# A tower over embedding tables: ten resident tables instead of nine, and another order for the last two phases

## The chip, the cores and the metric

The kernel runs on one core of a Trainium2 chip. The core has a TensorE (PE in the profile), a VectorE (DVE), a ScalarE (ACT), a GpSimd (POOL) and a SyncE (SP), each with its own stream of instructions, and 16 DMA engines that all of them share. The metric is the device time of one execution in microseconds, the median of several runs.

## The reference

For 2048 samples, 26 embedding rows of 128 values are looked up (one from each table, by `ids`), and together with the dense row they make 27 features. The dot products of all 351 pairs of features and the dense row go through a perceptron of three layers.

```
e = jnp.stack([tbl_0[ids[:, 0]], ..., tbl_25[ids[:, 25]]], axis=1)
combined = jnp.concatenate([dense[:, None, :], e], axis=1)        # 27 x 128 a sample
interactions = jnp.einsum('bfd,bgd->bfg', combined, combined)
z = interactions[:, iu, ju]                                       # the 351 pairs above the diagonal
h = jnp.concatenate([z, dense], axis=1)                           # 479
h = jnp.maximum(h @ W_top1 + b_top1, 0.0)                         # 512
h = jnp.maximum(h @ W_top2 + b_top2, 0.0)                         # 256
y = h @ W_top3
```

## The kernel before

The samples are cut into 16 tiles of 128, and two tiles make a pair (0 to 7). Everything is staged by pairs. For a pair these kinds of work are done:

- **pick** (v, k): features of a small table that lies in SBUF. VectorE makes a one-hot matrix from the ids (line 579, eight instructions, four for each half), and TensorE multiplies the table, split into a high and a low part, with it (line 373, 16 matmuls); ScalarE moves the result from PSUM into `xt` (line 497). There are `OH` = 9 such tables for every pair; for pairs 0 and 1 there are three more, which lie where the weights of layer 1 and the interactions `z` come to lie later. A step with two picks in a row has them back to back on TensorE, and there is one one-hot buffer with two halves.
- **turn** (v, tl, j): features of the other tables. GpSimd gathers rows by an indirect DMA (line 353, 128 rows at a time, 17 gathers a tile, 14 for pairs 0 and 1) into one of five slots, TensorE transposes a group of three or four (line 387), and ScalarE moves it (line 508).
- **dots** (u, k), k from 0 to 7: the 27 x 27 products of 32 samples, one sample a matmul (line 406, listed as 64 instructions a step), into four PSUM banks in turn; ScalarE moves the even steps (line 519), VectorE the odd ones (line 597) into `zs`. Four steps make a tile.
- Then SP stores the tile's `z` to DRAM with four DMAs (line 279), and when all have landed loads it back in another shape with four (lines 300 and 303). For each tile SP takes these eight in order: store, load, next tile.
- **split** (u): VectorE cuts the loaded `z` into a high and a low part (lines 617 to 625, four instructions).
- **mlp1**, **mlp2**, **weigh** and **mlp3** (u): the three layers (lines 427, 440, 633 and 448), their results moved by ScalarE; SP stores y once mlp3 has been moved (line 308, `store_y`).

A list of such works, `program`, is written once, and every engine takes from it, in order, the kinds that it serves. `phase(u)` lays the dots of pair u beside the picks and turns of pair u + 1 in eight steps, with `split(u - 1)` in step 4, `mlp1(u - 1)` behind step 5 and `mlp2(u - 1)` in step 6. In the last two phases (u = 6 and 7) there are no perceptrons: phase 7 is only the eight steps of dots of pair 7, and behind it `last_perceptrons` puts those of pairs 5, 6 and 7 in a row. SP stores the last three y at its very end.

Of the kernel before, what the change touches and what calls it, by code (L numbers as in the profile page):

```python
# [5 lines left out]
F32 = mybir.dt.float32  # L6
# [6 lines left out]
P = 128  # L13
# [3 lines left out]
OH = 9  # L17
EXTRA = 3
EXTRA_OF = [3, 3]
# [64 lines left out]
def phase(u, pairs):  # L84

    v = u + 1
    more = v < pairs
    works = [("dense", v)] if more else []
    picks = picks_of(v) if more else []
    turns = [("turn", v, tl, j) for tl in range(TPP) for j in range(len(groups_of(v)))] if more else []  # L90
    if 2 <= u < pairs - 1:
        works.append(("weigh", u - 2))
    for k in range(STEPS):
        works += [("pick", v, picks[n]) for n in shared(len(picks), STEPS, k)]
        if k == 1 and 2 <= u < pairs - 1:
            works.append(("mlp3", u - 2))
        if k == H and u:
            works.append(("split", u - 1))
        if k == H + 2 and 0 < u < pairs - 2:
            works.append(("mlp2", u - 1))  # L100
        now = [turns[n] for n in shared(len(turns), STEPS, k)]
        works += now[:1] + [("dots", u, k)] + now[1:]
        if k == H + 1 and 0 < u < pairs - 2:
            works.append(("mlp1", u - 1))
# [7 lines left out]
def last_perceptrons(pairs):  # L112
    u = pairs - 1
    return [("mlp1", u - 2), ("mlp2", u - 2), ("weigh", u - 2), ("mlp1", u - 1), ("mlp3", u - 2), ("mlp2", u - 1),
            ("split", u), ("weigh", u - 1), ("mlp1", u), ("mlp3", u - 1), ("mlp2", u), ("weigh", u), ("mlp3", u)]


def dlrm_tower(nc, dense, dense_cols, ids, ids_rows, ids_rows_extra, gathered, picked, w1_pairs, w1_dense, b1, w2, b2, w3, z_dram,
# [17 lines left out]
    for u in range(NP):  # L136
        program += phase(u, NP)
    program += last_perceptrons(NP)


# [16 lines left out]
    with ExitStack() as ctx:  # L157
# [13 lines left out]

        with nc.sbuf_tensor("arrived", [P, OH + EXTRA, TD], F32) as arrived:
            pass
# [11 lines left out]
        zs = sb("zs", [P, 2, NF, Q])  # L185
        w2_sb = sb("w2_sb", [P, M1, N2])
# [18 lines left out]
        assert (KT + 1) * N1 == 2 * TD and (KT + 1) * CW == TD and EARLY * EXTRA <= M1 + M2 and EXTRA == 3  # L205
# [6 lines left out]
        high.append(zt_hi[0:VP].rearrange("p k n -> p (k n)"))  # L212
        low.append(zt_lo[0:VP].rearrange("p k n -> p (k n)"))
# [36 lines left out]
        zt_loaded = [sem(f"zt_loaded{i}") for i in range(TPP)]  # L250
        zt_high_ready = sem("zt_high_ready")
# [5 lines left out]
        y_stored = [sem(f"y_stored{i}") for i in range(2)]  # L257

# [6 lines left out]
        def _(sp):  # L265
# [5 lines left out]
            def store_z(t):  # L271
# [6 lines left out]
                for s in range(S):  # L278
                    sp.dma_start(zd[t % 2, 0:NF * ROW, s].rearrange("(f g) q -> f g q", f=NF),
                                 zs[COLS * s:COLS * s + NF, t % 2, 0:ROW, :])\  # L280
                        .then_inc(z_stored[t % 2], 16)

            def load_z(t):

                u, tl = divmod(t, TPP)
                if u == 0 and tl == 0:

                    sp.wait_ge(tp_ready, place["pick", EARLY - 1, OH + 2] + 1)
                elif tl == 0 and u == NP - 2:
# [5 lines left out]
                lines = zd[t % 2].rearrange("r s q -> r (s q)")
                for k in range(KT):
                    n = min(FPK, ROW - FPK * k)
                    first = FPK * k * NF + 1
                    rows = lines[first:first + n * NF].rearrange("(f g) b -> f g b", f=n)[:, 0:NK]
                    sp.dma_start(zt[u][0:n * NK, k, tl * P:(tl + 1) * P], rows).then_inc(zt_loaded[tl], 16)  # L300
                n = ROW - FPK * (KT - 1)
                rows = lines[ROW * ROW + ROW - NK:ROW * ROW + ROW]
                sp.dma_start(zt[u][n * NK:(n + 1) * NK, KT - 1, tl * P:(tl + 1) * P], rows).then_inc(zt_loaded[tl], 16)
# [17 lines left out]
            for t in range(TILES - TPP):  # L321
# [391 lines left out]
```

## Time and profile before

| | |
|---|---|
| median of 3 runs | 394.57 us (393.04 to 398.04) |
| the profiled execution's own time | 394.54 us |
| its span | 392.7 us |
| TensorE busy | 335.8 us (86%), 6132 matmuls |
| GpSimd busy | 252.6 us (64%) |
| VectorE busy | 247.0 us (63%) |
| ScalarE busy | 144.6 us (37%) |
| mean granted TensorE clock | 0.969 of full speed |

A busy share is a mean over stages that have different limits, and matmuls overlap each other, so a busy TensorE is not one at its peak. The time outside the span, 1.8 us here, lies before the first and behind the last instruction that the profile holds.

### The profile page before, as it was taken

To read this page: it belongs to the slowest core of one execution; us is meant where nothing else is said; L and a number is where in the kernel's file an instruction comes from. 1 tells how busy PE (TensorE), PEld (TensorE's weight loads), DVE (VectorE), ACT (ScalarE), POOL (GpSimd) and SP (SyncE) were. 2 spreads that over 40 slices of the span, in tenths; PEclk is the share of its full clock that TensorE was granted. 3 is DMA by queue.
4 is the path that set the end of the run, shared out by engine and by line. 5 is a ranking of instruction groups with operands and counts; after the bars stand their busy time and mean duration, and the time that the engine had idled before them with its cause. 6 is when DMAs were issued, how large, how long until landed. Compare 5 with 4: busy or idle time off the path is not lost.

```text
span 392.7 us, 14096 instructions
## 1 busy us (share of the span) xinstructions
PE 335.8 (86%) x6132; PEld 303.6 (77%) x6132; DVE 247.0 (63%) x719; ACT 144.6 (37%) x265; POOL 252.6 (64%) x268
## 2 busy tenths in 40 slices
PE   0676779986999999999969999799979999937996
PEld 0665668875989888888959888788979888837984
DVE  3799997877774588448762588258852879502120
ACT  2446443324443354334422344235423434311232
POOL 4777777775677777777777777777777777500000
PEclk9999999998999999999998999999989999975999
DMA  8999515262535363536252355335352444233300
GB/s 244 295 287 279 164 52 155 60 170 60 133 90 141 84 145 86 145 86 146 75 153 73 97 131 136 81 85 147 80 148 73 126 102 85 68 58 58 57 0 1
DMA packets 67985, 45.73 MB, mean 116 GB/s; under 512 B 52193, under 2 KB 59481, under 8 KB 67924
## 3 DMA queue, kind: packets, MB, share of 16 engines
q1 hardware_dynamic: 55716, 16.29, 19.2%
q0 software_dynamic: 8320, 17.06, 16.1%
q10 hardware_dynamic: 3888, 11.49, 9.3%
q8 instruction: 48, 0.79, 0.9%
q14 instruction: 13, 0.11, 0.1%
HBM read 39.05 MB, written 5.76 MB: 114 GB/s over the span
## 4 chain that ended last, share of the span: by engine, by line
PE 44%; POOL 27%; issue 14%; DVE 10%; DMA 3%; ACT 2%; ACTq 0%; DVEq 0%
POOL x L353 27%; PE ps_t L373 19%; DVE onehot L579 9%; PE ps_m L427 8%; PE ps_g L406 8%; PE ps_m L440 5%; PE ps_t L387 4%; DMA ids_b<-in_ids_rows 2%; DMA x<-in_tbl,idx 1%; ACT xt L497 1%; PE ps_m L448 1%; DVE table_lo L587 1%; ACT w_hi L524 0%; ACT table_hi L481 0%; DVE w_lo L606 0%
## 5 line engine op out<-in xcount | busy, mean ns | idle before, releaser
L353 POOL DMA_INDIRECT x<-in_tbl,idx x260 | 251.8, 968 | 87.3 <-issue 77.8
L579 DVE TENSOR_SCALAR onehot<-ids_b,row_id 125x256 fp32r<-125x256 int32 x576 | 182.0, 386 | 88.4 <-PE ps_t L373 83.0
L373 PE MATMUL ps_t<-onehot,table_lo 125*128 125x256 f32 x576 | 149.8, 297 | 30.2 <-DVE onehot L579 16.4
L373 PE MATMUL ps_t<-onehot,table_hi 125*128 125x256 f32 x576 | 142.2, 284 | 0.0
L373 PEld LDWEIGHTS ps_t<-onehot,table_lo 125*128 125x128 f32 x576 | 110.6, 192 | 37.3 <-issue 22.0
L373 PEld LDWEIGHTS ps_t<-onehot,table_hi 125*128 125x128 f32 x576 | 111.0, 193 | 0.0
L497 ACT COPY xt<-ps_t 128x256 f32<-128x256 f32 x78 | 52.7, 675 | 127.1 <-PE ps_t L373 123.4
L406 PE MATMUL ps_g<-xt 128*27 128x27 f32 x4096 | 56.0, 196 | 9.9 <-issue 9.0
L406 PEld LDWEIGHTS ps_g<-xt 128*27 128x27 f32 x4096 | 46.2, 107 | 23.1 <-issue 21.0
L508 ACT COPY xt<-ps_t 128x384 f32<-128x384 f32 (+1 forms) x76 | 49.0, 645 | 16.3 <-PE ps_t L387 16.3
L387 PE MATMUL ps_t<-ident,x 128*128 128x128 f32 x260 | 42.3, 278 | 9.7 <-DMA x<-in_tbl,idx 9.0
L387 PEld LDWEIGHTS ps_t<-ident,x 128*128 128x128 f32 x260 | 29.9, 141 | 13.7 <-issue 12.8
L532 ACT ACTIVATE h<-ps_m,b_sb 128x256 f32<-128x256 f32 x32 | 15.2, 476 | 42.2 <-PE ps_m L427 42.2
L427 PE MATMUL ps_m<-zt_hi,w_lo 117*128 117x256 f32 x96 | 29.9, 312 | 0.0
L440 PE MATMUL ps_m<-h,w_sb 128*128 128x256 f32 x128 | 29.1, 380 | 0.1
L427 PE MATMUL ps_m<-zt_hi,w_hi 117*128 117x256 f32 x96 | 29.0, 302 | 0.0
L427 PE MATMUL ps_m<-zt_lo,w_hi 117*128 117x256 f32 x96 | 29.0, 302 | 0.0
L440 PEld LDWEIGHTS ps_m<-h,w_sb 128*128 128x128 f32 x128 | 23.7, 190 | 4.0 <-ACT h L532 1.1
L597 DVE COPY zs<-ps_g 128x216 f32<-128x216 f32 x32 | 12.1, 377 | 18.8 <-PE ps_g L406 17.6
L519 ACT COPY zs<-ps_g 128x216 f32<-128x216 f32 x32 | 10.9, 340 | 31.6 <-PE ps_g L406 29.4
L427 PEld LDWEIGHTS ps_m<-zt_hi,w_lo 117*128 117x128 f32 x96 | 20.3, 212 | 0.3
L427 PEld LDWEIGHTS ps_m<-zt_lo,w_hi 117*128 117x128 f32 x96 | 20.5, 213 | 0.0
(51 smaller groups left out, 206.2 us busy)
## 6 DMA issues: line engine op xcount, KB each, us to landing
z_scratch<-zs SPq DMA_DIRECT2D x64, 87.8 KB
arrived<-in_tbl SPq DMA_DIRECT2D x12, 448.0 KB
ids_b<-in_ids_rows ACTq DMA_DIRECT2D x8, 640.0 KB
x<-in_tbl,idx POOLq DMA_INDIRECT x260
ids_b<-in_ids_rows ACTq DMA_DIRECT2D x8, 512.0 KB
arrived<-z_scratch SPq DMA_DIRECT2D x32, 58.5 KB
dn<-in_dense_cols ACTq DMA_DIRECT2D x8, 128.0 KB, 3.1
arrived<-z_scratch SPq DMA_DIRECT2D x16, 52.0 KB
```

What stands on the lines that cost most here:

```text
L353: pool.indirect_dma_start(x[:, n % XR, i, :], None, table, bass.IndirectOffsetOnAxis(ap=idx[:, v * TPP + tl, f:f + 1], axis=0))\
L373: mm = nc.tensor.matmul(ps_t[:, n % 2, 0:CW], tables[k][part][:, c * D:(c + 1) * D], onehot[0:VP, c, :], start=(c == 0 and part == 1), sto ...
L387: mm = nc.tensor.transpose(ps_t[:, n % 2, i * P:(i + 1) * P], x[:, g % XR, i, :], ident[:])
L406: mm = nc.tensor.matmul(ps_g[COLS * s:COLS * s + NF, k % DG, q * NF:(q + 1) * NF], one, one, start=True, stop=True)
L427: mm = nc.tensor.matmul(bank_of_layer(u, "mlp1", m), w1_hl[w][0:rows, k, m * P:(m + 1) * P], cols, start=((k, w, z) == products[0]), stop= ...
L440: mm = nc.tensor.matmul(bank_of_layer(u, "mlp2", m), w2_sb[:, k, m * P:(m + 1) * P], h1[:, k, :], start=(k == 0), stop=(k == M1 - 1))
L497: nc.scalar.copy(xt[:, v % 2, :, feature], ps_t[:, n % 2, 0:CW]).then_inc(tp_moved, 1)
L508: nc.scalar.copy(xt[:, v % 2, tl * P:(tl + 1) * P, first:first + count], ps_t[:, n % 2, 0:count * P].rearrange("p (f b) -> p b f", f=count ...
L519: nc.scalar.copy(zs[:, t % 2, :, g * GQ:(g + 1) * GQ], ps_g[:, k % DG, 0:GQ * NF].rearrange("p (q g) -> p g q", q=GQ)).then_inc(dots_moved ...
L532: nc.scalar.activation(h1[:, m, :], bank_of_layer(u, "mlp1", m), ACT.Relu, bias=b1_sb[:, m:m + 1]).then_inc(mlp_moved, 1)
L579: last = nc.vector.tensor_scalar(onehot[0:VP, c, :], ids_k, row_id[0:VP, c:c + 1], None, ALU.is_equal)
L597: nc.vector.tensor_copy(zs[:, t % 2, :, g * GQ:(g + 1) * GQ], ps_g[:, k % DG, 0:GQ * NF].rearrange("p (q g) -> p g q", q=GQ))\
```

## The change

`OH` becomes 10 and the extra tables two. Pairs 0 and 1 still pick 12 tables and gather 14 a tile; pairs 2 to 7 pick ten instead of nine and gather 16 a tile instead of 17, in four groups of four instead of five groups.

The phases 6 and 7 become one (`last_phases`). The dots of pair 6 stand two steps to a step in its first half; the picks of pair 7 are done in six steps; the perceptron of pair 5 stands inside (split and mlp1 in step 4, mlp2 in step 5), `split(6)` in step 6, and the dots of pair 7 in steps 6 and 7 and behind them. Then come the perceptrons of pairs 6 and 7.

The dots of pair 7 take two samples in a matmul (54 x 54, of which the two diagonal blocks are used), half as many matmuls; their results go to `zs_two`, which lies in the `xt` of pair 6. Of the last tile's z, SP and ScalarE store two pieces each, and SP and GpSimd load two each. `store_y(5)` stands in SP's loop between the store and the load of tile 14.

```diff
-OH = 9
-EXTRA = 3
-EXTRA_OF = [3, 3]
+OH = 10
+EXTRA = 2
+EXTRA_OF = [2, 2]
...
-def last_perceptrons(pairs):
-    u = pairs - 1
-    return [("mlp1", u - 2), ("mlp2", u - 2), ("weigh", u - 2), ("mlp1", u - 1), ("mlp3", u - 2), ("mlp2", u - 1),
-            ("split", u), ("weigh", u - 1), ("mlp1", u), ("mlp3", u - 1), ("mlp2", u), ("weigh", u), ("mlp3", u)]
+def last_phases(pairs):
+
+    u = pairs - 2
+    v = pairs - 1
+    works = [("dense", v), ("weigh", u - 2)]
+    picks = picks_of(v)
+    turns = [("turn", v, tl, j) for tl in range(TPP) for j in range(len(groups_of(v)))]
+    slots = STEPS - 2
+    for k in range(STEPS):
+        if k < slots:
+            works += [("pick", v, picks[n]) for n in shared(len(picks), slots, k)]
+        if k == 1:
+            works.append(("mlp3", u - 2))
+        if k == H:
+            works += [("split", u - 1), ("mlp1", u - 1)]
+        if k == slots - 1:
+            works.append(("mlp2", u - 1))
+        if k == slots:
+            works += [("weigh", u - 1), ("split", u)]
+        if k < STEPS - 1:
+            works += [turns[n] for n in shared(len(turns), STEPS, k)]
+        if k < H:
+            works += [("dots", u, 2 * k), ("dots", u, 2 * k + 1)]
+        if k >= slots:
+            works += [("dots", v, 2 * (k - slots)), ("dots", v, 2 * (k - slots) + 1)]
+    works += [turns[n] for n in shared(len(turns), STEPS, STEPS - 1)]
+    works += [("dots", v, k) for k in range(H, STEPS)]
+    return works + [("mlp1", u), ("mlp3", u - 1), ("mlp2", u), ("weigh", u), ("split", v), ("mlp1", v), ("mlp3", u), ("mlp2", v),
+                    ("weigh", v), ("mlp3", v)]
...
-                for s in range(S):
+                for s in range(S if t < TILES - 1 else TWO):
...
+                for k in range(KT + 1 if t < TILES - 1 else KT - 1):
+                    sp.dma_start(*z_lines(t, k)).then_inc(zt_loaded[tl], 16)
...
-            for t in range(TILES - TPP):
+            for t in range(TILES):
                 u, tl = divmod(t, TPP)
                 store_z(t)
                 if tl == 0 and u >= 2:
                     store_y(u - 2)
                 load_z(t)
-            for t in (TILES - 2, TILES - 1):
-                store_z(t)
-                load_z(t)
-            store_y(NP - 3)
             store_y(NP - 2)
...
+            t = TILES - 1
+            pool.wait_ge(tp_ready, place["pick", NP - 1, 1] + 1)
+            pool.wait_ge(z_stored[t % 2], (t // 2 + 1) * 16 * S)
+            for k in range(KT - 1, KT + 1):
+                pool.dma_start(*z_lines(t, k)).then_inc(zt_rest_loaded, 16)
...
+                for q in range(GQ if u == NP - 1 else 0):
+                    for h in range(S // TWO):
+                        first = (k * GQ + q) * S + h * TWO
+                        two = xt[:, u % 2, first:first + TWO, :].rearrange("p s f -> p (s f)")
+                        mm = nc.tensor.matmul(ps_g[S // TWO * COLS * h:S // TWO * COLS * h + TWO * NF, k % DG,
+                                                   q * TWO * NF:(q + 1) * TWO * NF], two, two, start=True, stop=True)
...
+            def store_last_z():
+                t = TILES - 1
+
+                act.wait_ge(dots_moved[0], (t + 1) * (H // 2))
+                act.wait_ge(dots_moved[1], (t + 1) * (H // 2))
+                act.wait_ge(zt_loaded[t % 2], (t // 2) * 16 * (KT + 1))
+                for s in range(TWO, S):
+                    act.dma_start(zd[t % 2, 0:NF * ROW, s].rearrange("(f g) q -> f g q", f=NF), z_of_sample(t, s))\
+                        .then_inc(z_stored[t % 2], 16)
```

On SP, the end of its stream before: tile 14 is stored (`z_scratch<-zs`) and loaded (`arrived<-z_scratch`), then tile 15, and the three y (`out_y<-y_sb`) stand behind all.

```order
L279 DMA z_scratch<-zs 702x1x32 [waits zt_loaded0,dots_moved1,dots_moved0]
L279 DMA z_scratch<-zs 702x1x32 x3
L300 DMA arrived<-z_scratch 117x1x128 [waits z_stored0]
L300 DMA arrived<-z_scratch 117x1x128
L300 DMA arrived<-z_scratch 104x1x128
L303 DMA arrived<-z_scratch 13x128
L279 DMA z_scratch<-zs 702x1x32 [waits zt_loaded1,dots_moved1,dots_moved0]
L279 DMA z_scratch<-zs 702x1x32 x3
L300 DMA arrived<-z_scratch 117x1x128 [waits z_stored1]
```

And the same place now, from the store of tile 14 on:

```order
L326 DMA z_scratch<-xt 702x1x32 [waits zt_loaded0,dots_moved1,dots_moved0]
L326 DMA z_scratch<-xt 702x1x32 x3
L344 DMA out_y<-y_sb 1x256 [waits mlp_moved]
L339 DMA arrived<-z_scratch 117x1x128 [waits z_stored0]
L339 DMA arrived<-z_scratch 117x1x128
L339 DMA arrived<-z_scratch 104x1x128
L339 DMA arrived<-z_scratch 13x128
L326 DMA z_scratch<-xt 702x1x32 [waits zt_loaded1,dots_moved1,dots_moved0]
L326 DMA z_scratch<-xt 702x1x32
L339 DMA arrived<-z_scratch 117x1x128 [waits z_stored1]
L339 DMA arrived<-z_scratch 117x1x128
```

The store of pair 5's y, with its wait on `mlp_moved`, now stands ahead of the loads of tile 14 and of everything of tile 15.

On TensorE, the end of the stream now, from the dots of the last tile (54x54) on; L470 is mlp1, L491 mlp3 and L483 mlp2, and rows of the same matmul without a wait are not repeated here:

```order
L444 MATMUL ps_g<-xt 54x54 [waits dots_moved1]
L444 MATMUL ps_g<-xt 54x54 x15
L470 MATMUL ps_m<-table_hi,w_lo 128x256 [waits mlp_moved,zt_ready]
L470 MATMUL ps_m<-table_hi,w_lo 128x256 [waits mlp_moved]
L491 MATMUL ps_m<-h2w,ones 1x256 [waits mlp_moved,h2w_ready]
L483 MATMUL ps_m<-h,w_sb 128x256 [waits mlp_moved]
```

The mlp3 behind the first mlp1 here is that of pair 5, the mlp1 and mlp2 are those of pair 6. Before, mlp1 and mlp2 of pair 5 stood ahead of these, behind the dots of pair 7.

On VectorE, step 4 of the last phases now: the two halves of a one-hot, then the split of pair 5, which releases `zt_ready` to the mlp1 of pair 5 on TensorE.

```order
L638 TENSOR_SCALAR onehot<-ids_b,row_id 125x256 [waits onehot_used,ids_b_loaded1]
L638 TENSOR_SCALAR onehot<-ids_b,row_id 125x256 x3
L638 TENSOR_SCALAR onehot<-ids_b,row_id 125x256 [waits tp_ready]
L638 TENSOR_SCALAR onehot<-ids_b,row_id 125x256 x3
L681 CAST zt_hi<-dn 128x256 [waits dense_loaded2,mlp_ready]
L689 CAST zt_hi<-arrived 117x768 [waits zt_loaded1,zt_loaded0]
L691 TENSOR_TENSOR zt_lo<-dn,zt_hi 128x256 [waits zt_high_ready]
L694 TENSOR_TENSOR zt_lo<-arrived,zt_hi 117x768 [waits zt_high_ready]
```

VectorE's own order of split and one-hots is as in the other phases; on TensorE mlp1 follows the picks of that step at once, where in the other phases a turn, dots, a pick, a turn and dots stand between.

## Rows read from the trace of the kernel before

**Rows 1.** The page: span, and the chain that ended last by engine.

```profile
span 392.7 us, 14096 instructions
...
PE 44%; POOL 27%; issue 14%; DVE 10%; DMA 3%; ACT 2%; ACTq 0%; DVEq 0%
```

**Rows 2.** Groups by line, whole span: busy us, mean ns, idle before and releasers.

```profile
L353 POOL DMA_INDIRECT x<-in_tbl,idx x260 | 251.8, 968 | 87.3 <-issue 77.8 <-PE ps_t L387 5.4 <-DMA idx<-in_ids 4.1
```

**Rows 3.** Timeline of TensorE: first matmul of a phase's picks (start us, us).

```profile
100.16 0.28 PE L373 MATMUL ps_t<-onehot,table_lo 125*128 125x256 f32 x1
...
139.59 0.36 PE L373 MATMUL ps_t<-onehot,table_lo 125*128 125x256 f32 x1
...
310.98 0.36 PE L373 MATMUL ps_t<-onehot,table_lo 125*128 125x256 f32 x1
```

**Rows 4.** Waits, whole span: us in total, times, longest us.

```profile
PE ps_t L387 <- DMA x<-in_tbl,idx: 9.0, 4, 3.2
```

**Rows 5.** Chain of waits, phase 5 (start us, us, what): a pick alone, two picks.

```profile
298.27 1.89 PE ps_t L373 x16
300.16 3.45 PE ps_m L440 x16
...
304.61 2.08 PE ps_t L373 x16
...
306.71 0.68 ACT xt L497
307.39 2.35 PE ps_t L373 x16
309.74 0.33 PE ps_t L387 x3
```

**Rows 6.** Groups by line from 160 to 200 us: eight steps of dots.

```profile
L406 PE MATMUL ps_g<-xt 128*27 128x27 f32 x512 | 6.9, 192 | 0.1
```

**Rows 7.** Busy us by engine, then granted clock, DMA share and GB/s, 205 to 210 us.

```profile
205.00:210.00 5.00, 5.00 (x31) 5.00 (x31) 0.26 (x1) 0.95 (x2) 3.78 (x4) 0.67 0.21 57
```

**Rows 8.** Chain of waits at the end: dots of pair 7, mlp1 of pairs 5 and 7, last copy.

```profile
346.73 2.44 issue
349.17 1.74 PE ps_g L406 x124
...
357.16 0.71 PE ps_g L406 x41
357.87 7.72 PE ps_m L427 x48
...
379.01 5.71 PE ps_m L427 x48
...
390.16 0.61 PE ps_m L448 x2
...
390.79 0.36 ACT y_sb L545
```

**Rows 9.** Timeline of VectorE: one one-hot, and the split of a pair.

```profile
326.59 2.60 DVE L579 TENSOR_SCALAR onehot<-ids_b,row_id 125x256 fp32r<-125x256 int32 x8 [0.60 <-PE ps_t L373]
329.11 0.28 DVE L617 CAST zt_hi<-dn 128x256 fp32r<-128x256 f32 x1
...
330.12 0.95 DVE L625 TENSOR_TENSOR zt_lo<-arrived,zt_hi 117x768 fp32r<-117x768 f32 x1
```

**Rows 10.** Timeline of SP's DMA issues: a store of y, then the last tile's z.

```profile
329.71 0.74 SPq L308 DMA_DIRECT2D out_y<-y_sb  x1
...
362.47 3.37 SPq L279 DMA_DIRECT2D z_scratch<-zs  x4
368.36 2.25 SPq L300 DMA_DIRECT2D arrived<-z_scratch  x3
370.65 0.48 SPq L303 DMA_DIRECT2D arrived<-z_scratch  x1
```

**Rows 11.** Timeline of VectorE: the split of pair 7 begins when its z has landed.

```profile
373.45 0.56 DVE L620 CAST table_hi<-arrived 117x768 fp32r<-117x768 f32 x1 [3.10 <-DMA arrived<-z_scratch]
```

More of the change, by code:

```diff
@@ L86, in phase @@
     v = u + 1
[L87 to L91, printed above, removed]
+    works = [("dense", v)]
+    picks = picks_of(v)
+    turns = [("turn", v, tl, j) for tl in range(TPP) for j in range(len(groups_of(v)))]
+    if u >= 2:
         works.append(("weigh", u - 2))
@@ L109, in phase @@
     return works
[L112 to L115 removed]
+def last_phases(pairs):
+    u = pairs - 2
+    v = pairs - 1
+    works = [("dense", v), ("weigh", u - 2)]
+    picks = picks_of(v)
+    turns = [("turn", v, tl, j) for tl in range(TPP) for j in range(len(groups_of(v)))]
+    slots = STEPS - 2
[20 more added lines that the diff above has]
+                    ("weigh", v), ("mlp3", v)]
 def dlrm_tower(nc, dense, dense_cols, ids, ids_rows, ids_rows_extra, gathered, picked, w1_pairs, w1_dense, b1, w2, b2, w3, z_dram,
@@ L135, in dlrm_tower @@
     program = first_features()
-    for u in range(NP):
+    for u in range(NP - 2):
         program += phase(u, NP)
-    program += last_perceptrons(NP)
+    program += last_phases(NP)
     inflow = [work for work in program if work[0] in ("pick", "turn")]
@@ L169, in dlrm_tower @@
         x = sb("x", [P, XR, TG, D])
-        with nc.sbuf_tensor("arrived", [P, OH + EXTRA, TD], F32) as arrived:
+        with nc.sbuf_tensor("arrived", [P, OH + EXTRA + 1, TD], F32) as arrived:
             pass
@@ L285, in load_z @@
                 u, tl = divmod(t, TPP)
-                if u == 0 and tl == 0:
-                    sp.wait_ge(tp_ready, place["pick", EARLY - 1, OH + 2] + 1)
-                elif tl == 0 and u == NP - 2:
+                if tl == 0 and u == NP - 2:
                     sp.wait_ge(tp_ready, place["pick", NP - 1, 1] + 1)
-                elif tl == 0 and u < NP - 2:
+                elif tl == 0 and 0 < u < NP - 2:
                     sp.wait_ge(mlp_ready, layer_place["mlp1", u - 1, M1 - 1] + 1)
                 sp.wait_ge(z_stored[t % 2], (t // 2 + 1) * 16 * S)
[L295 to L303, printed above, removed]
+                for k in range(KT + 1 if t < TILES - 1 else KT - 1):
+                    sp.dma_start(*z_lines(t, k)).then_inc(zt_loaded[tl], 16)
             def store_y(u):
@@ L559, in _ @@
                     serve[work[0]](*work[1:])
+                if work == ("dots", NP - 1, STEPS - 1):
+                    store_last_z()
         @block.vector
```

52 lines of the change are left out of this document (41 added, 11 removed).

## The prediction

> **What bounds the kernel now.** I read the page first. The chain that ended last is TensorE for 44% and GpSimd for 27% of the span [rows 1], so two engines take turns. The groups by line give GpSimd's price: a gather is busy 0.97 us, and 77.8 us of issue idle over 255 gathers add 0.3, so one gather costs 1.27 us [rows 2]. With 34 gathers a pair that is 43.2 us. The timeline of TensorE gives the length of a phase as the time between the first picks of two phases [rows 3]: phase 1 takes 39.4 us (100.16 to 139.59), phases 2 to 5 take 171.4, or 42.85 each. The reader is to see that the latter is GpSimd's number. The waits confirm it: TensorE waited four times for a gather, 9.0 us in all, once in each of phases 2 to 5 by the timeline and never in phase 1, where gathers were still ahead [rows 4]. So 39.4 us, and 40.0 with the mlp3 of 0.6 that phase 1 lacks [rows 8], is what TensorE needs by itself for a phase. The slack against GpSimd is under 3 us.
>
> The last stretch is another regime. The chain of waits shows the dots of pair 7 at the rate at which instructions come: 124 matmuls in 1.7 us, then some 2.4 us of issue idle, over and over [rows 8]. With their weight loads that is about 250 instructions in 4 us, some 62 in a us. Then three perceptrons run back to back, and their TensorE time hides the way of the last z through DRAM.
>
> **Up to 100 us: nothing.** Pairs 0 and 1 pick 12 tables and gather 14 a tile as before, in the same order. Only which ids come with which load changes. Cover: VectorE's one-hots and table splits pace this stretch. 0 us.
>
> **Phases 1 to 5: the tenth table.** GpSimd loses two gathers a pair: 32 x 1.27 = 40.7 us. TensorE gains one pick, 1.9 to 2.1 us alone [rows 5], I take 2.0. With ten picks in eight steps, steps 3 and 7 have two in a row where only step 7 had. Two in a row take 309.74 - 304.61 = 5.1 us, 1.1 more than two alone, since the second waits for a bank to be moved and for its one-hot [rows 5]. Two transposes and a group fewer give back about 0.3 (0.33 for a group of three [rows 5]). So +2.8: phase 1 goes from 39.4 to 42.2, and the others need 40.0 + 2.8 = 42.8 on TensorE. That is over GpSimd's 40.7, so TensorE becomes the bound, and the gather waits go. What is late next is TensorE itself. Phases 2 to 5 stay where they are, 42.8 against 42.85. Phase 6 begins at 310.98 + 2.8 - 0.2 = **313.6** (before: 310.98). Bounds: the second pick in a row may cost 0.7 (one ScalarE copy [rows 5]) to 1.5 more, a pick 1.9 to 2.35, which is -2.5 to +4 over five phases.
>
> **The joined phases 6 and 7.** TensorE's work up to the last dots: two picks alone 4.0; four times two in a row 20.5; eight turns at 0.5; sixteen steps of dots at 6.9 / 8 = 0.86 [rows 6], 13.8; mlp3 0.6; mlp1 5.7 [rows 8]; mlp2 3.45 [rows 5]. Sum 52.0. Waits that the new order adds:
> - mlp1 of pair 5 stands right behind the second pick of step 4, and needs the split. VectorE first makes the second half of a one-hot, which waits for that pick (half of 2.60), then splits for 1.96 us [rows 9]: 3.4 us in which TensorE stands. Queued behind it are all picks and dots left.
> - After such a wait TensorE's clock is down: the granted clock was 0.67 in the mean of 205 to 210 us, behind a wait of 3.2 us for a gather [rows 4, 7], so part of it ran at 1.2 instead of 2.4 GHz. An mlp1 right behind the idle end of the dots took 7.72 us, one in full swing 5.71 [rows 8]: +2.0.
> - The dots of the last tile wait for ScalarE's copy of the last turn: 0.7 [rows 5].
>
> The dots of pair 6, two steps together: steps 0 to 3 hold some 1,250 instructions in 23.7 us, 53 in a us, under the 62 that arrived at the end of the kernel. I take no stall; bound +4, two of the idle stretches of rows 8.
>
> The dots of pair 7 by two samples are not in the trace. Half the instructions at the same rate would be 0.43 a step, twice the columns for each at the same overlap 1.72. I take the 0.86 of the plain step, its nearest row: the number of products written is doubled and the number of instructions halved. Bounds -3.4 and +6.9. Their copies are twice as long, yet even at 0.68 for 256 elements [rows 5] one takes 1.2 us and each engine has two steps, 1.7 us, for it.
>
> The Trainium skill, TensorEngine Tiling (Array Packing), section Theoretical Speedup, speaks against this edit: up to 32 columns of the stationary side four matmuls run beside each other, up to 64 only two. By that rule, the upper bound would hold; what rows 6 show, 64 instructions in 0.86 us, leaves open whether the array or the supply of instructions sets it.
>
> Last dots at 313.6 + 52.0 + 3.4 + 2.0 + 0.7 = **371.8** (before: about 357.9 [rows 8], but with a whole perceptron still to come that is now done).
>
> **The end.** Three queues carry the last z, which saves two stores (1.7) and two loads of SP's time. But SP now has `store_y(5)` ahead of the loads of tile 14, and that waits for mlp3 of pair 5, which TensorE does only behind mlp1 of pair 6. Queued behind it on SP: the four loads of tile 14, both stores and both loads of tile 15; VectorE's split of pair 7 and TensorE's mlp1 of pair 7 wait for these, and ScalarE's two early stores don't help, since the loads need all four. From the last dots: mlp1 5.7, mlp3 0.6, copy 0.4 [rows 8], store of y 0.7, loads of tile 14 2.7, two stores 1.7, landing 2.5 (365.84 to 368.36) [rows 10]; then GpSimd's two loads, which the trace doesn't have, priced as gathers at 1.27 each, 2.5, landing 2.3 (371.13 to 373.45) [rows 10, 11], and the rest of the split 1.7 [rows 9]. Sum 20.8. TensorE has 5.7 + 0.6 + 3.5 = 9.8 us of work meanwhile, so it idles 11 us, and mlp1 of pair 7 runs at 7.7 again. Behind it the end is as before: 392.7 - 384.7 = 8.0 [rows 1, 8]. 371.8 + 20.8 + 7.7 + 8.0 = **408.3**, with the 1.8 us outside the span 410. Bounds of GpSimd's loads: 0.5 each, SP's small load, to twice a gather: -1.5 to +2.5. The sum is made against the profiled 394.54, which is the median (394.57).
>
> **Rivals.**
> - GpSimd stays the bound, and the tenth pick goes into TensorE's waits: phases 2 to 5 fall to 40.7, phase 1 stays. That is 8.4 + 2.8 less: 399 us, not slower. For it: 9.0 us of gather waits [rows 4] are there to be filled. Against: 39.4 us of TensorE's own in a phase without such waits [rows 3]. It decides where pick and second pair cost less than 0.7 us a phase together. 12%.
> - SP is not held at `store_y(5)`, the change's three queues work as written: the loads of tile 14 end 4.0 us behind the last dots (stores, landing and loads, 8.6 us, from 4.6 us earlier), then stores, landings and split as above, 14.7 instead of 20.8: 404. The order of SP's stream speaks against it. 8%.
> - Twos cost double for each step, by the mechanism above: 410 + 6.9 = 417. Rows 8 speak against it, where supply is the limit. 12%.
> - The forecast: 68%.
>
> **Numbers.** A measurement of this kernel can tell about 2%, 7.9 us: under 386.7 is faster, over 402.5 slower. Slower holds the forecast, the second and the third rival but for a low tail of the forecast (its bounds reach 402 only if most fall low together): 0.80. Within 2%: the first rival and that tail: 0.17. Faster: the first and second rival together with low bounds: 0.03. The range 400 to 417 takes in the forecast with its bounds, the second rival, and reaches to the first and third.
>
> **What would show it.** In the profile after: distances of 42 to 43 us between the first picks of phases 1 to 5, with no gather waits on TensorE and GpSimd waiting for transposes; a wait of TensorE for VectorE's split of about 3.4 us ahead of the mlp1 of pair 5, with a clock below full behind it; on SP a wait for ScalarE's y copy just ahead of the loads of tile 14; TensorE idle some 11 us ahead of the last mlp1. Phases of under 41 us, or a last mlp1 that waits less than 3 us, would make the prediction wrong. Steps of dots of pair 7 far from 0.86 us would show the third rival or its opposite.

## The result, and the profile after

| | before | after |
|---|---|---|
| median of the runs | 395.5 us (393.0 to 398.0) | 411.6 us (409.3 to 412.8) |
| ratio | | 1.039 [1.034, 1.044] |
| profiled execution, its span | 394.5 us, 392.7 us | 410.5 us, 408.7 us |
| mean granted TensorE clock | 0.969 | 0.978 |

The changed kernel is 16 us slower, in the median and in the span alike. Of the runs below, two executions of the version with all of it, the profiled one among them, were over 1.5% longer than its fastest, and its ratio leaves them out. Where the 16 us went is read from a few views of the profile after. In it the picks are line 410, the turns 424, the dots 449 and by twos 444, the layers 470, 483 and 491, the split 681 to 694.

The page first, the span and the chain that ended last, by engine:

```profile
span 408.7 us, 13779 instructions
...
PE 72%; DVE 15%; issue 5%; DMA 3%; ACT 2%; SPq 1%; ACTq 1%; POOL 0%; DVEq 0%; POOLq 0%
```

GpSimd, 27% of that chain before [rows 1], is gone from it. The waits over the whole span say the same (us in total, times, longest us):

```profile
POOL x L385 <- PE ps_t L424: 20.2, 17, 3.1
...
PE ps_m L470 <- DVE table_lo L694: 9.6, 1, 9.6
...
PE ps_m L470 <- DVE zt_lo L694: 3.2, 1, 3.2
```

GpSimd now waits for TensorE's transposes, 20.2 us against 5.4 [rows 2]; TensorE's four waits for gathers [rows 4] are not in the list any more. Two new waits of TensorE stand there instead, 9.6 and 3.2 us, both for a split. The first picks of phases 1, 2 and 6 in TensorE's timeline, which answer to [rows 3]:

```profile
101.64 0.39 PE L410 MATMUL ps_t<-onehot,table_lo 125*128 125x256 f32 x1
...
142.98 0.39 PE L410 MATMUL ps_t<-onehot,table_lo 125*128 125x256 f32 x1
...
313.84 0.38 PE L410 MATMUL ps_t<-onehot,table_lo 125*128 125x256 f32 x1
```

Phase 1 takes 41.3 us, phases 2 to 5 take 170.9 or 42.7 each, and phase 6 begins 2.9 us later than before. Behind that, in the same timeline, the wait for the split of pair 5, and the dots of pair 7 by twos (128 instructions are four steps):

```profile
346.91 0.58 PE L470 MATMUL ps_m<-zt_hi,w_lo 117*128 117x256 f32 x1 [3.24 <-DVE zt_lo L694]
...
363.52 3.41 PE L444 MATMUL ps_g<-xt 128*54 128x54 f32 x128
366.86 0.66 PE L424 MATMUL ps_t<-ident,x 128*128 128x128 f32 x4
368.26 3.41 PE L444 MATMUL ps_g<-xt 128*54 128x54 f32 x128 [0.74 <-ACT xt L551]
...
392.18 0.58 PE L470 MATMUL ps_m<-table_hi,w_lo 117*128 117x256 f32 x1 [9.58 <-DVE table_lo L694]
```

The last dots end at 371.6, and the last mlp1 begins at 392.2 after 9.6 us of idle time. What that waits for is in SP's timeline of DMA issues, the counterpart of [rows 10]:

```profile
367.65 3.37 SPq L326 DMA_DIRECT2D z_scratch<-xt  x4
379.26 0.24 SPq L344 DMA_DIRECT2D out_y<-y_sb  x1
379.55 2.79 SPq L339 DMA_DIRECT2D arrived<-z_scratch  x4
382.46 1.63 SPq L326 DMA_DIRECT2D z_scratch<-xt  x2
386.71 1.53 SPq L339 DMA_DIRECT2D arrived<-z_scratch  x2
```

Tile 14 is stored by 371.0 and not loaded before 379.6, since the store of y stands between and has to wait for mlp3. The chain of waits then runs through the last tile's stores, GpSimd's loads and VectorE's split (start us, us, what):

```profile
378.31 0.54 PE ps_m L491 x2
...
378.87 0.37 ACT y_sb L602
379.26 0.24 SPq L344
...
383.30 3.40 DMA z_scratch<-xt
...
387.38 0.68 POOL arrived L393
388.05 2.18 DMA arrived<-z_scratch
...
392.18 8.53 PE ps_m L470 x48
```

The last row there also shows what idle time costs afterwards: this mlp1 took 8.5 us, where the mlp1 of pair 7 took 5.71 before [rows 8]. The stretches of the two mlp1 behind a wait (us, busy us of each engine, then granted clock, DMA share, GB/s):

```profile
343.30:350.60 7.30, 4.06 (x23) 3.85 (x22) 3.55 (x11) 1.14 (x2) 0.00 (x0) 0.77 0.19 40
...
392.10:400.60 8.50, 8.43 (x48) 8.32 (x48) 0.02 (x1) 1.42 (x3) 0.00 (x0) 0.66 0.00 0
```

A granted clock of 0.66 is a mean between the two levels, so a good part of that mlp1 ran at 1.2 GHz.

**Where the 16.0 us of the span went**, from first picks, last dots and last mlp1 of both traces:

| | before | after | difference |
|---|---|---|---|
| to the start of phase 6 | 310.98 | 313.84 | +2.9 |
| to the last dots | 46.9 | 57.8 | +10.9 |
| to the last mlp1 | 21.1 | 20.6 | -0.6 |
| the last mlp1 | 5.7 | 8.5 | +2.8 |
| to the end | 8.0 | 8.0 | 0 |

The 10.9 us are a balance. Pair 5's mlp1 and mlp2, moved ahead of the last dots, cost 13.9 us there (3.2 of wait, 7.2, 3.5), and the tenth pick comes on top. Against that, the dots of pair 7 by twos lost the idle stretches that they had before [rows 8]: between the start of phase 6 and the last dots TensorE's issue idle ahead of dots was 8.2 us, and is 0.6 now. The groups of the one-sample dots in the two pages, whole span:

```profile
L406 PE MATMUL ps_g<-xt 128*27 128x27 f32 x4096 | 56.0, 196 | 9.9 <-issue 9.0
...
L449 PE MATMUL ps_g<-xt 128*27 128x27 f32 x3584 | 49.6, 193 | 4.0 <-issue 2.1
```

Behind the last dots the leaving of pair 5's layers bought 0.6: there the way of the last z, with SP held at the store of y, sets the time, and TensorE idles in the place of the work that left.

### The profile page after: what moved, and what is told of

Same layout as the page of the kernel before. It is cut to its first block, busy times and chain, and to the rows that moved or that the text cites. A ratio compares the mean times of both kernels' runs of the same rounds, so it can differ in the third digit from the quotient of the medians.

```text
span 408.7 us, 13779 instructions
## 1 busy us (share of the span) xinstructions
PE 348.7 (85%) x5960; PEld 314.3 (77%) x5960; DVE 260.0 (64%) x767; ACT 145.8 (36%) x259; POOL 243.1 (59%) x258
## 4 chain that ended last, share of the span: by engine, by line
PE 72%; DVE 15%; issue 5%; DMA 3%; ACT 2%; SPq 1%; ACTq 1%; POOL 0%; DVEq 0%; POOLq 0%
PE ps_t L410 34%; DVE onehot L638 13%; PE ps_m L470 12%; PE ps_g L449 11%; PE ps_t L424 6%; PE ps_m L483 6%; DMA ids_b<-in_ids_rows 2%; PE ps_g L444 2%; PE ps_m L491 1%; DMA z_scratch<-xt 1%; SPq L339 1%; DVE table_lo L646 1%; DMA arrived<-z_scratch 1%; ACTq L576 1%; ACT xt L540 0%
## 5 line engine op out<-in xcount | busy, mean ns | idle before, releaser
L385 POOL DMA_INDIRECT x<-in_tbl,idx x248 | 241.0, 972 | 94.7 <-issue 70.0
L638 DVE TENSOR_SCALAR onehot<-ids_b,row_id 125x256 fp32r<-125x256 int32 x640 | 199.7, 382 | 91.0 <-PE ps_t L410 84.8
L410 PE MATMUL ps_t<-onehot,table_lo 125*128 125x256 f32 x640 | 167.1, 298 | 36.3 <-DVE onehot L638 22.9
L410 PEld LDWEIGHTS ps_t<-onehot,table_lo 125*128 125x128 f32 x640 | 122.0, 191 | 47.1 <-issue 28.4
L410 PE MATMUL ps_t<-onehot,table_hi 125*128 125x256 f32 x640 | 157.5, 283 | 0.0
L410 PEld LDWEIGHTS ps_t<-onehot,table_hi 125*128 125x128 f32 x640 | 122.6, 192 | 0.3 <-issue 0.3
L449 PE MATMUL ps_g<-xt 128*27 128x27 f32 x3584 | 49.6, 193 | 4.0 <-issue 2.1
L449 PEld LDWEIGHTS ps_g<-xt 128*27 128x27 f32 x3584 | 40.3, 104 | 16.3 <-issue 14.6
L551 ACT COPY xt<-ps_t 128x512 f32<-128x512 f32 (+1 forms) x64 | 45.3, 710 | 2.0 <-PE ps_t L424 2.0
L470 PE MATMUL ps_m<-zt_hi,w_lo 117*128 117x256 f32 x96 | 28.5, 296 | 3.2 <-DVE zt_lo L694 3.2
L483 PE MATMUL ps_m<-h,w_sb 128*128 128x256 f32 x128 | 29.2, 381 | 0.1
L470 PE MATMUL ps_m<-zt_hi,w_hi 117*128 117x256 f32 x96 | 27.7, 289 | 0.0
L470 PE MATMUL ps_m<-zt_lo,w_hi 117*128 117x256 f32 x96 | 27.7, 288 | 0.0
L483 PEld LDWEIGHTS ps_m<-h,w_sb 128*128 128x128 f32 x128 | 23.7, 190 | 4.0 <-ACT h L589 1.1
L470 PEld LDWEIGHTS ps_m<-zt_hi,w_lo 117*128 117x128 f32 x96 | 18.9, 197 | 3.6 <-DVE zt_lo L694 3.4
L470 PE MATMUL ps_m<-table_hi,w_lo 117*128 117x256 f32 (+1 forms) x32 | 10.6, 331 | 10.1 <-DVE table_lo L694 9.6
L470 PEld LDWEIGHTS ps_m<-zt_lo,w_hi 117*128 117x128 f32 x96 | 18.9, 197 | 0.0
```

The costliest lines, as they stand in the source:

```text
L385: pool.indirect_dma_start(x[:, n % XR, i, :], None, table, bass.IndirectOffsetOnAxis(ap=idx[:, v * TPP + tl, f:f + 1], axis=0))\
L410: mm = nc.tensor.matmul(ps_t[:, n % 2, 0:CW], tables[k][part][:, c * D:(c + 1) * D], onehot[0:VP, c, :], start=(c == 0 and part == 1), sto ...
L449: mm = nc.tensor.matmul(ps_g[COLS * s:COLS * s + NF, k % DG, q * NF:(q + 1) * NF], one, one, start=True, stop=True)
L470: mm = nc.tensor.matmul(bank_of_layer(u, "mlp1", m), w1_hl[w][0:rows, k, m * P:(m + 1) * P], cols, start=((k, w, z) == products[0]), stop= ...
L483: mm = nc.tensor.matmul(bank_of_layer(u, "mlp2", m), w2_sb[:, k, m * P:(m + 1) * P], h1[:, k, :], start=(k == 0), stop=(k == M1 - 1))
L551: nc.scalar.copy(xt[:, v % 2, tl * P:(tl + 1) * P, first:first + count], ps_t[:, n % 2, 0:count * P].rearrange("p (f b) -> p b f", f=count ...
```

## The experiments

My theory after the result: the order of the last two phases costs the time, in two places that can be mended alone (SP held at the store of y, TensorE at the split), and a part is the tenth table. Rivals: the loss is all the table's, or the matmuls by twos, or the way through three queues. The kernel before took 395.6 us beside the runs with y behind, the split earlier and the two on the tables, 395.1 beside the picks apart, the dots one sample a matmul and the version with all of it, and 394.8 beside the other three; each ratio is against it.

**The store of y behind.** One edit in SP's stream:

```diff
-                if tl == 0 and u >= 2:
+                if tl == 0 and 2 <= u < NP - 1:
                     store_y(u - 2)
                 load_z(t)
+            store_y(NP - 3)
             store_y(NP - 2)
```

> The changed kernel with one edit: the store of pair 5's y stands behind the loads of the last tile again, as it did before the change. Theory (SP is held at that store until mlp3 of pair 5 has been moved, and with it all of the last z): loads of tile 14 follow its store, the last mlp1 starts some 6 us earlier (about 386 instead of 392 us in the profile), TensorE idles about 3.5 instead of 9.6 us ahead of it, and the time falls from 411.6 to 404 to 406 us. Rival (the way of the last z through DRAM and GpSimd's two loads set the end, wherever the store of y stands): within 1.5 us of 411.6.

406.6 us, ratio 1.028 [1.023, 1.032]: 5.0 us less than the changed kernel. SP's timeline in it:

```profile
365.94 3.37 SPq L326 DMA_DIRECT2D z_scratch<-xt  x4
373.54 2.77 SPq L339 DMA_DIRECT2D arrived<-z_scratch  x4
376.43 1.61 SPq L326 DMA_DIRECT2D z_scratch<-xt  x2
380.32 2.23 SPq L339 DMA_DIRECT2D arrived<-z_scratch  x2
```

The loads of tile 14 start 3.7 us behind the last dots (369.9) instead of 8.0, and TensorE idles 5.4 us ahead of the last mlp1 instead of 9.6. I expected 3.5, but the stores of tile 14 now take 4.2 us to land (369.31 to 373.54); before, those of tile 15 took 2.5 [rows 10]. The traced execution, 403.6 us, is the shortest of the four (the others took 405.3 to 407.9), and in it the mlp1 of pair 5 ran at full speed. So the trace shows the mechanism, and the median says that it is worth about 5 us.

**The split of pair 5 one step earlier.**

```diff
+        if k == H - 1:
+            works.append(("split", u - 1))
         if k == H:
-            works += [("split", u - 1), ("mlp1", u - 1)]
+            works.append(("mlp1", u - 1))
```

> The changed kernel with one edit: the split of pair 5 stands in step 3 of the joined phases, mlp1 of pair 5 stays in step 4. Theory (TensorE stands 3.2 us for the split and then runs mlp1 for 1.4 us longer at a lowered clock): both go, 411.6 - 4.6 = 407 us (405.5 to 408.5), mlp1 of pair 5 at 5.8 us. Rival (the split only takes the place of a later wait: VectorE's one-hots and copies come later by its 2 us and TensorE waits for them): 410 to 412 us, with a longer wait of a pick for its one-hot in step 4.

405.9 us, ratio 1.027 [1.024, 1.029], 5.7 us less. TensorE goes from the last pick of the step to mlp1 with no wait, and mlp1 takes 5.7 us where it took 7.2:

```profile
343.00 0.28 PE L412 MATMUL ps_t<-onehot,table_hi 125*128 125x256 f32 x1
343.12 0.28 PE L472 MATMUL ps_m<-zt_hi,w_lo 117*128 117x256 f32 x1
```

The split waited on VectorE for the second half of a one-hot, which itself waited for the pick just ahead of mlp1; this is shown too.

**Both together.** The two diffs above.

> The changed kernel with both mendings, the store of y of pair 5 back at the end of SP's stream and the split of pair 5 one step earlier, nothing else. Alone they were worth 5.0 and 5.7 us. Theory: they lie one behind the other on the path (the split ahead of the last dots, the store behind them), so they add: 411.6 - 10.7 = 401 us. Rival: they overlap, since TensorE idles 5.4 us behind the last dots already with the first alone and data set the end: 403.5 to 405 us.

401.4 us, ratio 1.016 [1.013, 1.020], 10.1 us less than the changed kernel: they add, since one lies ahead of the last dots and the other behind. What is left is in two rows of its trace, TensorE's wait ahead of the last mlp1 and the clock behind it:

```profile
383.43 0.58 PE L473 MATMUL ps_m<-table_hi,w_lo 117*128 117x256 f32 x1 [5.05 <-DVE table_lo L697]
```

```profile
383.40:391.40 8.00, 7.97 (x49) 7.84 (x50) 0.00 (x0) 1.42 (x3) 0.00 (x0) 0.71 0.00 0
```

**The tables alone, from both sides.** The changed kernel with nine tables, and the kernel before with ten; the constants are the edit (with the buffers and waits that follow from them), here the first, and its reverse for the other:

```diff
-OH = 10
-EXTRA = 2
-EXTRA_OF = [2, 2]
+OH = 9
+EXTRA = 3
+EXTRA_OF = [3, 3]
```

> The changed kernel with nine resident tables as before (three extra ones, 17 gathers a tile), and the new order of the last phases, twos and three queues kept. Theory (the tenth table costs about 2 us in phase 1, nothing in phases 2 to 5, about 3 us in the joined phases): 411.6 - 5 = 406.5 us (404.5 to 408.5), phases 2 to 5 at 42.9 us again, with TensorE waiting for gathers; most of the loss stays, so it lies in the end. Rival (the tenth table is the whole loss): 395 to 399 us. Second rival (with 34 gathers GpSimd holds up the joined phases): 410 or more, with a wait for gathers there.

409.7 us, ratio 1.037 [1.032, 1.042]: 1.9 us less, not 5, and the interval overlaps that of the changed kernel. Its trace holds waits of 3.6 and 9.5 us for the two splits, much as the changed kernel's; with them the loss stays.

> The kernel before with ten resident tables and nothing else of the change. Theory (TensorE takes over as the bound): phase 1 longer by 2 to 3 us, phases 2 to 5 at 42.7 us, phase 6 longer by 3 us: 395.5 + 5 = 400.5 us (398.5 to 402). Rival (gathers saved count, the pick goes into TensorE's waits): phases 2 to 5 at 41 us or less, 386 to 391 us.

396.7 us, ratio 1.003 [0.999, 1.007], which is 1.2 us more than before by the medians and 2.8 at most. Its profiled execution, its slowest (398.2 us), has these first picks of phases 1 and 6:

```profile
101.41 0.28 PE L368 MATMUL ps_t<-onehot,table_lo 125*128 125x256 f32 x1
...
314.13 0.39 PE L368 MATMUL ps_t<-onehot,table_lo 125*128 125x256 f32 x1
```

So phases 1 to 5 take 212.7 us, as in the changed kernel (212.2), against 210.8 before [rows 3], and phase 1 begins 1.3 to 1.5 us later in both (but only 0.2 later, at 100.36, in the run with y behind, which has ten tables too). The tenth table by itself moves little, 1 to 2 us by these medians and neither clear of the noise: a phase of 42.7 us is reached from GpSimd's side with nine and from TensorE's side with ten. My expectations of these two runs, which gave the table some 5 us, failed; the new order of the end has the bulk of the loss.

**The picks of phases 1 to 5 apart.** With ten picks in eight steps, two steps have two in a row. Here every pick has a step of dots, an mlp1 or an mlp2 behind it:

```diff
+            works.append(p[k])
...
+            if k == 5:
+                works.append(("mlp1", u - 1))
+            elif k == 7:
+                works.append(("mlp2", u - 1))
+            else:
+                n = k - (k > 5) - (k > 7)
+                works += [turns[n], ("dots", u, n)]
```

> The changed kernel with the works of phases 1 to 5 in another order: ten picks, behind each of them a step of dots or a layer of the perceptron, so that no two picks stand next to each other; the joined phases stay. Theory (of the tenth table's price, about 1.1 us are the second pick's wait for its one-hot, twice a phase): no wait of a pick for its one-hot in these phases, 40.5 to 41.3 us a phase instead of 42.7 (GpSimd's 32 gathers need 40.1 to 40.7), 411.6 - 8 = 403.5 us (401.5 to 406). Rival (the picks cost their matmuls, the waits only move to other places): phases of 42 us or more, 408 to 412 us.

407.3 us, ratio 1.029 [1.024, 1.034]: 4.3 us less, half of what I expected. Phases 2 to 5 as one stretch (us, busy us of PE and of the others, clock, DMA share, GB/s), in the changed kernel:

```profile
142.98:313.84 170.86, 164.59 (x3089) 149.29 (x3081) 115.65 (x361) 64.82 (x121) 123.87 (x129) 1.00 0.44 111
```

and with the picks apart:

```profile
141.93:309.26 167.33, 163.18 (x3083) 149.56 (x3080) 116.05 (x361) 64.43 (x120) 122.89 (x129) 1.00 0.45 113
```

TensorE stood 6.3 us of these four phases and now stands 4.2, and its waits for one-hots (6.5 us over phases 1 to 5) are gone; its busy time is nearly the same. The second pick of two in a row did cost idle time, but TensorE's own work of some 41 us a phase is the floor, and most of what I took for waits was work.

**Dots of pair 7 one sample a matmul**, in `zs` as before:

```diff
...
-                for q in range(GQ if u == NP - 1 else 0):
+                for q in range(0):
...
-                for q in range(GQ if u < NP - 1 else 0):
+                for q in range(GQ):
...
```

> The changed kernel with the dots of pair 7 one sample a matmul again (twice as many instructions). Theory (at the end the supply of instructions, some 62 in a us, sets the dots): from the first to the last dots of pair 7 13 to 15 us instead of 8.1, with issue idle of TensorE, 411.6 + 6 = 417.5 us (415.5 to 420). Rival (with the picks and perceptrons before them the instructions are there in time, and two samples a matmul save nothing): 410 to 413 us.

417.5 us, ratio 1.058 [1.053, 1.062], 5.9 us more. In its chain of waits, the dots of pair 7:

```profile
363.02 1.87 PE ps_g L449 x122
364.89 2.10 issue
...
370.38 1.60 PE ps_g L449 x127
371.98 2.12 issue
```

Some 125 matmuls run in 1.6 to 1.9 us and then 2.1 us pass in which nothing the profile shows holds TensorE: the pattern of [rows 8]. The eight steps take 11.7 us with this, against 8.1 by twos, and the mlp1 of pair 6 behind them 7.4 instead of 6.6. That is 4.4 of the 5.9 us; the profiled execution, at 413.0, was the fastest of these runs, so the trace does not hold the rest. The twos are no part of the loss; without them it would be larger.

**The last z on SP alone**, four stores and four loads, none on ScalarE and GpSimd:

```diff
-                for s in range(S if t < TILES - 1 else TWO):
+                for s in range(S):
...
-                for k in range(KT + 1 if t < TILES - 1 else KT - 1):
+                for k in range(KT + 1):
...
-            for k in range(KT - 1, KT + 1):
-                pool.dma_start(*z_lines(t, k)).then_inc(zt_rest_loaded, 16)
...
-                if work == ("dots", NP - 1, STEPS - 1):
-                    store_last_z()
...
```

> The changed kernel, but the last tile's z goes on SP's queue alone as in the kernel before: four stores and four loads in a row, none on ScalarE or GpSimd; all else as changed. Theory: the three queues save on SP two stores (1.7 us) and about one us of loads, since GpSimd's two start 0.7 us behind SP's; so the last mlp1 starts 2.5 to 3 us later: 414 us. Rival: ScalarE's stores are early and idle and GpSimd's loads land last, so the queues buy nothing: 411.5 us.

413.1 us, ratio 1.045 [1.042, 1.049]: 1.5 us more by the medians, 2.3 by the ratios, whose intervals overlap. SP's timeline at the end:

```profile
381.81 2.79 SPq L339 DMA_DIRECT2D arrived<-z_scratch  x4
384.72 3.74 SPq L326 DMA_DIRECT2D z_scratch<-xt  x4
391.29 2.77 SPq L339 DMA_DIRECT2D arrived<-z_scratch  x4
```

The last tile's stores and loads hold SP for 6.5 us instead of 3.2, and TensorE's idle time ahead of the last mlp1 is 12.6 us instead of 9.6. That is the theory's 3 us, but ScalarE, without stores to issue, no longer holds up the mlp1 of pair 6 (5.9 us instead of 6.6), so the way from the last dots to the last mlp1 is only 2.2 us longer, 22.8 instead of 20.6; the runs give 1.5 to 2.3. The queues seem to help a little, and are not what made the kernel slower. The Trainium skill, DMA: Bandwidth & Descriptors, section Issuing engines are not separate DMA queues, says that several issuing engines save only the time it takes to initiate the transfers, usually little. By the trace that is just what they save, 3.3 us of SP's time, which is not little where SP's issues are the path.

**A version with all of it.** The picks apart, in the last two phases too (so that the split of pair 5 is two picks ahead of its mlp1); mlp2 of pair 5 behind the last dots, where TensorE had idled; on SP, the stores of tiles 14 and 15 ahead of their loads, and the y at the end (the branch of `if False` is never taken):

```diff
+    after = {0: [turns[0], ("dots", u, 0)], 1: [("mlp3", u - 2), turns[1], ("dots", u, 1)], 2: [turns[2], ("dots", u, 2)],
+             3: [turns[3], ("dots", u, 3), ("dots", u, 4)], 4: [("split", u - 1), turns[4], ("dots", u, 5)],
+             5: [("dots", u, 6), ("dots", u, 7)], 6: [turns[5], ("mlp1", u - 1)], 7: [turns[6], ("dots", v, 0)] if False else [turns[6]],
+             8: [turns[7]], 9: [("dots", v, k) for k in range(STEPS)]}
...
+    return works + [("mlp2", u - 1), ("weigh", u - 1), ("split", u), ("mlp1", u), ("mlp3", u - 1), ("mlp2", u), ("weigh", u),
+                    ("split", v), ("mlp1", v), ("mlp3", u), ("mlp2", v), ("weigh", v), ("mlp3", v)]
...
-                if tl == 0 and u >= 2:
+                if tl == 0 and 2 <= u < NP - 1:
                     store_y(u - 2)
-                load_z(t)
+                if t < TILES - 2:
+                    load_z(t)
+            load_z(TILES - 2)
+            load_z(TILES - 1)
+            store_y(NP - 3)
```

> The changed kernel with all that the runs so far point to: picks apart in all phases, the split of pair 5 a pick ahead of its mlp1, mlp2 of pair 5 behind the last dots as cover, on SP the store of the last tile ahead of the loads of the one before, and the store of pair 5's y at the end. Theory: phases 1 to 5 at about 41 us (8 less), in the joined phases four doubled picks (4.4), the wait for the split and its clock (4.6) and most of the last wait (9.6 and the clock's 2) gone: 411.6 - 28 = 384 us (380 to 390), below the kernel before. Rival (the last z's way through DRAM comes back as a wait, since all of pair 7 is now nearer to the end): 391 to 398, with over 5 us of waiting ahead of the last mlp1.

393.2 us in the median of all ten executions, ratio 0.994 [0.990, 0.997]: 18 us less than the changed kernel, within 2% of the kernel before, and short of what I expected. The traced execution took 396.7 us, the second longest of the ten. TensorE's timeline in it has two waits for splits, and VectorE's shows why the second came late:

```profile
364.56 0.38 PE L478 MATMUL ps_m<-table_hi,w_lo 117*128 117x256 f32 x1 [3.03 <-DVE table_lo L702]
...
379.35 0.57 PE L478 MATMUL ps_m<-table_hi,w_lo 117*128 117x256 f32 x1 [3.03 <-DVE table_lo L702]
```

```profile
375.21 0.35 DVE L710 TENSOR_SCALAR h2w<-h,w_sb 128x256 f32<-128x256 f32 x1 [10.71 <-ACT h L603]
376.94 0.48 DVE L714 SCALAR_TENSOR_TENSOR h2w<-h,w_sb,h2w 128x256 f32<-128x256 f32 x1 [1.37 <-ACT h L603]
377.34 0.29 DVE L689 CAST table_hi<-dn 128x256 fp32r<-128x256 f32 x1
377.54 0.55 DVE L697 CAST table_hi<-arrived 117x768 fp32r<-117x768 f32 x1
```

The casts of the split follow the weighing (lines 710 and 714) with no wait for data of their own: the z had landed, and VectorE stood for ScalarE's copy of mlp2. Ahead of the first wait that copy was itself late, since ScalarE issued its two z stores first (358.6 to 361.1). The mlp1 behind each wait took 7.4 us.

**The same with the splits ahead of the weighings.**

```diff
-             8: [turns[7]], 9: [("dots", v, k) for k in range(STEPS)]}
+             8: [turns[7]], 9: [("split", u)] + [("dots", v, k) for k in range(STEPS)]}
...
-    return works + [("mlp2", u - 1), ("weigh", u - 1), ("split", u), ("mlp1", u), ("mlp3", u - 1), ("mlp2", u), ("weigh", u),
-                    ("split", v), ("mlp1", v), ("mlp3", u), ("mlp2", v), ("weigh", v), ("mlp3", v)]
+    return works + [("mlp2", u - 1), ("weigh", u - 1), ("mlp1", u), ("mlp3", u - 1), ("split", v), ("mlp2", u), ("weigh", u),
+                    ("mlp1", v), ("mlp3", u), ("mlp2", v), ("weigh", v), ("mlp3", v)]
```

> The kernel of run e7_all, but the split of pair 6 stands ahead of the dots of pair 7 instead of behind the weighing of pair 5, and the split of pair 7 ahead of the weighing of pair 6. In e7_all each of these splits was queued on VectorE behind a weighing that waits for ScalarE, TensorE stood 3.03 us twice ahead of an mlp1, and each mlp1 behind it took 7.4 us instead of 5.8 at a granted clock of 0.77 to 0.79. Theory: the order of VectorE is what is left; both waits and both slow mlp1 go, 2 x (3.0 + 1.6) = 9 us: 384 us, ratio about 0.97. Rival: the last z lands no earlier than the split of pair 7 began (377.3 in e7_all), the data are the bound there, and only the first wait goes: 388 to 389 us.

**385.3 us, ratio 0.976 [0.973, 0.978]**, faster than both kernels. VectorE's split of pair 7 now begins when its z lands, some 7 us earlier than in the version above:

```profile
363.08 0.29 DVE L689 CAST table_hi<-dn 128x256 fp32r<-128x256 f32 x1
370.35 0.56 DVE L697 CAST table_hi<-arrived 117x768 fp32r<-117x768 f32 x1 [6.99 <-DMA arrived<-z_scratch]
```

and ends at 372.1, just as TensorE comes to the last mlp1, so the way of the last z is nearly the bound again. Both mlp1 run without a wait at the full clock:

```profile
362.00:367.90 5.90, 5.90 (x50) 5.77 (x50) 1.02 (x3) 1.90 (x4) 0.63 (x1) 1.00 0.53 86
...
372.10:378.10 6.00, 6.00 (x50) 5.80 (x50) 0.76 (x3) 1.90 (x4) 0.00 (x0) 1.00 0.01 3
```

The two waits and the two slow mlp1 were 2 x (3.0 + 1.5) = 9.0 us in the long execution traced above; the medians moved by 7.9, the ratios by 7.0. It is a bundle: the share of its other edits (mlp2 behind the dots, the stores ahead of the loads, the picks apart in the last two phases) was not run apart.

## Why the prediction held

The forecast was 410 us, the runs gave 411.6, with the mechanisms that it named. Point by point:

- **Phases 1 to 5.** TensorE did become the bound, the gather waits went, and GpSimd waits for transposes instead. Phase 1 took 41.3 us (42.2 predicted), the others 42.7 each (42.8). Phase 6 began at 313.8 (313.6), but that is luck in part, by two misses that cancel: phase 1 began 1.5 us later than before, where I had put nothing (one issue idle of 1.25 us at 69.7 in the dots of pair 0 is most of that, and the run with y behind has only 0.2 of it), and phase 1 itself grew by 1.9, not 2.8. The runs on the tables alone put the worth of the tenth table at 1 to 2 us of the whole by the medians; the +2.6 that I gave it at the start of phase 6 is above both and just inside the interval of the second (2.8 at most). And the second pick of two in a row cost less than the 1.1 us that I put in: TensorE's waits for one-hots in phases 1 to 5 are 6.5 us for ten such pairs, 0.65 each.
- **The split of pair 5.** 3.24 us of wait, 3.4 predicted, by the mechanism named: moving the split removed all of it. The clock behind it: mlp1 took 7.2 us, 1.5 over full speed, 2.0 predicted. In the run with y behind, though, the same wait of 3.24 us was followed by an mlp1 at full speed (5.8 us), so this term is not sure to be paid.
- **Twos.** 0.84 us a step, 0.86 predicted. In the groups by line over the dots of pair 7 the 256 matmuls are 6.8 us busy, as the 512 of eight plain steps were [rows 6]:

```profile
L444 PE MATMUL ps_g<-xt 128*54 128x54 f32 x256 | 6.8, 214 | 0.7 <-ACT xt L551 0.7
```

  By the rule of the Trainium skill, TensorEngine Tiling (Array Packing), section Theoretical Speedup, columns above 32 halve the number of matmuls side by side. With the plain step's 0.86 as the array's own time that makes a step of 1.7 us, and the trace does not agree with that estimate. Each matmul starts 26 ns behind the one before it, twice the 13 ns of the plain steps in the mean, with twice the columns, so the columns streamed per us stayed the same. This does not refute the rule itself: if the plain step is held by the supply of instructions and not by the array, which the prediction left open, twos could cost 0.84 with half as many side by side, and no run tells the two apart. The price was right, by its nearest row and not by a mechanism; what the edit bought I had not worked out: one sample a matmul in the same place ran into the supply of instructions (2.1 us for some 125 matmuls) and was 5.9 us slower.
- **The last dots.** 371.6, 371.8 predicted; ScalarE's copy of the last turn 0.74 (0.7), and 0.6 of issue idle in the dots of pair 6, where I took no stall.
- **The way of the last z.** 20.6 us from the last dots to the last mlp1, 20.8 predicted, and again the terms moved against each other. mlp1 of pair 6 took 6.6, not 5.7: it waited 0.5 for ScalarE, which was issuing its two z stores (2.2 us) instead of moving a bank. The store of y took 0.2 (0.7), the landing of tile 15's stores 2.6 from the end of SP's issues (2.5), GpSimd's two loads and their landing 3.7 (4.8), since one such issue is 0.6 us and not a gather's 1.27. TensorE idled 9.6 instead of 11, because its own work in that time was 11.0 us and not 9.8.
- **The last mlp1.** 8.5, 7.7 predicted, at a clock of 0.66; the end behind it 8.0, as predicted.
- **The rivals.** GpSimd as the bound and the free SP queue fell by the waits above; the doubled twos by 0.84 us. The run with y behind is the second rival made true: I priced it at 404, it took 406.6. Its way from the last dots to the last mlp1 was 16.4 us, not 14.7, with stores that landed later than the 2.5 us of [rows 10]; the rest of that miss is not in the trace, which is of an execution of 403.6.

What the prediction did not see is that the loss hung on order and not on amount: with the same tables, twos and queues, the last version above is 26 us shorter. The work that the change adds is a pick of some 2 us a phase, in phases that gathers had held to nearly the same length.

## What to carry over

A perceptron moved forward out of a tail buys there no more than the chain of transfers leaves, and costs its full length where it lands: here 13.9 us against 0.6, or against 4.7 with the store of y behind (16.4 us from the last dots to the last mlp1, 21.1 before). Move it only so far that the tail's engine still has work until the data come. Ahead of each wait in an in-order queue, list what stands behind it: a 0.2 us store of y and a weighing each held up a whole last layer here. And place the producer of a matmul's operand (the split) ahead of work that itself waits for the matmuls just before, since a wait of 3 us is often paid again in the clock.

## What was not expected of the hardware

- The granted clock after a wait is not a function of the wait alone. Behind 3.24 us mlp1 took 7.2 us in the changed kernel and 5.8 in the run with y behind; behind 3.03 us it took 7.4 twice; behind 5.05, 9.6, 10.3 and 12.6 us it took 7.9, 8.5, 7.5 and 8.1. The Trainium skill, TensorE: Matmul & The Clock Gate, section Part 1: The HAM clock gate (the "warmup" mystery), says that the clock is at half after idle time and that the number of matmuls which run at the lower clock varies from run to run. The rows agree, and in the run with y behind the mean granted clock of the four executions lay between 0.982 and 0.992.
- The issue idle of about 2.1 us for each some 125 matmuls of 27 columns, with their weight loads, came at the end of the kernel, where nothing but dots ran. The same dots between picks (matmuls of 256 columns) show such stalls three times in the changed kernel, 2.1 us in all, and the matmuls of 54 columns none.
- Stores of z landed 2.5 us behind their issue when SP alone stored, and 4.2 us when ScalarE's two stores came on top (the run with y behind). With the z laid out by twos and SP alone it was 2.8 us (388.5 to 391.3), so the layout alone does not explain it. A second queue shortened the issuing; that it lengthened the landing fits these rows, and no run took it alone.
